# A decoder layer on one core: the feed-forward's bias moved to GpSimd, a tile for the finished sequence, new order tables

**Profile.** How to read it: one execution, slowest core, us unless ns; L and a number is a source line. 1 busy time by engine, 2 the same in 40 slices (tenths; PEclk the granted TensorE clock), 3 DMA queues, 4 the chain that set the end, 5 groups by cost and what they waited for, 6 DMA issues and landing times.

```text
span 2280.0 us, 63391 instructions
## 1 busy us (share of the span) xinstructions
PE 2047.2 (90%) x20552; PEld 1708.4 (75%) x20552; DVE 1819.7 (80%) x3584; ACT 1242.6 (55%) x2682; POOL 874.4 (38%) x1500
## 2 busy tenths in 40 slices
PE   3799999999999999999999999999999999999985
PEld 2577777777777777778777777777877777777773
DVE  4478888888888888888888888888888888888873
ACT  2255555555555555555555555555555555555551
POOL 3124334434433433443443343343344334334332
PEclk9799999999999999999999999999999999999997
DMA  7334344344344344434434434443443443444430
GB/s 138 89 104 113 105 115 115 103 115 113 102 116 109 103 115 109 113 102 113 123 102 116 104 102 116 114 109 104 118 115 103 112 113 102 116 107 110 105 90 24
DMA packets 165321, 244.81 MB, mean 107 GB/s; under 512 B 20128, under 2 KB 88464, under 8 KB 162200
## 3 DMA queue, kind: packets, MB, share of 16 engines
q1 hardware_dynamic: 163612, 244.21, 42.0%
q10 hardware_dynamic: 1664, 0.01, 0.1%
HBM read 53.13 MB, written 33.56 MB: 38 GB/s over the span
## 4 chain that ended last, share of the span: by engine, by line
PE 65%; POOL 10%; issue 9%; DVE 8%; ACT 4%; SPq 2%; DMA 2%; POOLq 1%; DVEq 0%; ACTq 0%
PE ps_misc L560 13%; PE ps_misc L546 12%; PE ps_attend L657 6%; PE ps_max L617 5%; PE ps_score L634 5%; PE ps_score L643 5%; PE ps_max L605 4%; PE ps_score L633 3%; POOL chain_t L1158 3%; PE ps_attend L675 3%; PE ps_attend L661 2%; DVE maxima_and_ident L951 2%; PE ps_misc L530 2%; POOL rstd_LN L1128 2%; PE ps_max L599 2%
## 5 line engine op out<-in xcount | busy, mean ns | idle before, releaser
L789 ACT ACTIVATE probs<-ps_score 128x384 f32<-128x384 f32 x1024 | 470.7, 493 | 279.3 <-PE ps_score L634 273.3
L951 DVE TENSOR_REDUCE maxima_and_ident<-ps_max 128x2 f32<-128x512 f32 (+1 forms) x768 | 480.6, 674 | 17.1 <-PE ps_max L605 13.0
L959 DVE TENSOR_REDUCE maxima_and_ident<-ps_max 128x4 f32<-128x480 f32 x512 | 316.0, 649 | 35.5 <-PE ps_max L617 32.9
L633 PE MATMUL ps_score<-q_stack,k_stack 128*128 128x128 f32 x1024 | 282.1, 276 | 66.8 <-ACT probs L789 59.4
L798 ACT ACTIVATE probs<-ps_score 120x512 f32<-120x512 f32 x512 | 293.4, 594 | 55.8 <-PE ps_score L643 43.9
L634 PE MATMUL ps_score<-q_stack,k_stack 128*128 128x256 f32 x1024 | 314.0, 335 | 0.0
L1164 POOL TENSOR_TENSOR res<-res,chain_n 128x512 f32<-128x512 f32 x64 | 82.0, 1281 | 580.9 <-ACT chain_n L832 580.9
L633 PEld LDWEIGHTS ps_score<-q_stack,k_stack 128*128 128x128 f32 x1024 | 195.5, 191 | 131.0 <-ACT probs L789 82.5
L643 PE MATMUL ps_score<-xq_stack,xk_stack 128*120 128x256 f32 x1024 | 231.7, 319 | 33.6 <-ACT probs L798 19.6
L1125 POOL TENSOR_SCALAR ve<-mv_LN 128x2 f32<-128x2 f32 x192 | 36.7, 191 | 538.3 <-DVE mv_LN L973 515.3
L1158 POOL TENSOR_TENSOR chain_t<-turned,chain_t 128x512 fp32r<-128x512 f32 x128 | 163.3, 1276 | 138.9 <-ACT chain_t L805 138.9
(11 more groups left out here) (148 smaller groups left out, 5131.1 us busy)
## 6 DMA issues: line engine op xcount, KB each, us to landing
k_stack<-k_nat SPq DMA_DIRECT2D x192, 256.0 KB, 3.8
q_stack<-q_nat SPq DMA_DIRECT2D x192, 256.0 KB, 5.0
xq_stack<-q_nat SPq DMA_DIRECT2D x192, 256.0 KB, 3.7
xk_stack<-scr_xk SPq DMA_DIRECT2D x192, 128.0 KB, 3.0
x_in<-in_x SPq DMA_DIRECT2D x64, 256.0 KB, 2.7
scr_xk<-k_nat SPq DMA_DIRECT2D x32, 512.0 KB, 2.9
out_y<-res SPq DMA_DIRECT2D x64, 256.0 KB, 2.2
ctx_in<-in_ctx SPq DMA_DIRECT2D x32, 240.0 KB, 3.3
```

The lines of the kernel that those rows point to most:

```text
L633: pe.matmul(bk[:, P:T], ks[:, h, P:T], qs[:, h, P:T], start=True, stop=True)
L789: act.activation(probs[:, h, :], bank_of("SCORE", i, b, h)[:, P:4 * P], ACT.Exp)\
L951: dve.tensor_reduce(o, ins, AX.X, ALU.max, negate=True).then_inc(sem("max_taken"), 1)
L959: dve.tensor_reduce(neg_max["x"][:, 4 * g:4 * g + 4, qb], bk, AX.X, ALU.max, negate=True).then_inc(sem("xmax_taken"), 1)
```

**Timings so far.**

| | us |
|---|---|
| median of 3 runs | 2280.75 (2279.62 to 2281.53) |
| the profiled execution | 2281.68, span 2280.0 |
| TensorE busy | 2047.2 (90% of the span) |
| TensorE loading weights (beside it) | 1708.4 (75%) |
| VectorE busy | 1819.7 (80%) |
| ScalarE busy | 1242.6 (55%) |
| GpSimd busy | 874.4 (38%) |

**Task.**

```python
def reference(x, ctx_1024, ...):
    x = x + attn(layernorm(x), ...)            # softmax(q k' / 4 + bias by distance, causal) v, then Wo, bo
    x = x + xattn(layernorm(x), ctx_1024, ...) # softmax(q k' / 4) v over 120 context rows, then Wo, bo
    h = layernorm(x) @ weight @ aux_weight1 @ aux_weight2
    return x + tanh(h + bias)
```

**Change tried.** The finished sequence is written to a tile of its own (`out_n`) by GpSimd's last add and stored from there; before it was added into `res` and stored from it. The tile of values `v_aug` is one instead of two. The feed-forward's bias was added by VectorE straight out of PSUM; now ScalarE copies the product out of PSUM, GpSimd adds the bias, and ScalarE's tanh follows as a stage of its own (`TANH`). The folding of biases ahead of the loop uses another bank. The tables of all engines are new: the step is cut at another place, and within it V comes behind the next sequence's first scores, LN2_T ahead of MAX_T, XQ ahead of the first scores, CTX_T behind FFN.

```diff
     "PE": (
-        ("LN2_T", -1, 0), ("XATTEND", -2, 1), ("SCORE", 0, 0), ("SCORE", 0, 1), ("XQ", -1, 0),
-        ("SCORE", 0, 2), ("SCORE", 0, 3), ("LN1_T", 1, 0), ("SCORE", 0, 4), ("SCORE", 0, 5),
-        ("XOUT_PROJ", -2, 0), ("SCORE", 0, 6), ("SCORE", 0, 7), ("K", 1, 0), ("SCORE", 0, 8),
-        ("XMAX", -1, 0), ("XMAX", -1, 1), ("XMAX", -1, 2), ("SCORE", 0, 9), ("SCORE", 0, 10),
-        ("Q", 1, 0), ("XMAX", -1, 3), ("XMAX", -1, 4), ("SCORE", 0, 11), ("CTX_T", 0, 0),
-        ("SCORE", 0, 12), ("ATTEND", 0, 0), ("SCORE", 0, 13), ("XMAX", -1, 5), ("SCORE", 0, 14),
-        ("XMAX", -1, 6), ("SCORE", 0, 15), ("XMAX", -1, 7), ("LN3_T", -2, 0), ("ATTEND", 0, 1),
-        ("XMAX_T", -1, 0), ("FFN", -2, 0), ("MAX", 1, 0), ("MAX", 1, 1), ("MAX", 1, 2),
-        ("XK", 0, 0), ("XSCORE", -1, 0), ("XSCORE", -1, 1), ("MAX", 1, 3), ("MAX", 1, 4),
-        ("XSCORE", -1, 2), ("MAX", 1, 5), ("XSCORE", -1, 3), ("MAX", 1, 6), ("XSCORE", -1, 4),
-        ("MAX", 1, 7), ("OUT_PROJ", 0, 0), ("MAX", 1, 8), ("MAX", 1, 9), ("XSCORE", -1, 5),
-        ("XV", 0, 0), ("XATTEND", -1, 0), ("XSCORE", -1, 6), ("MAX", 1, 10), ("MAX", 1, 11),
-        ("V", 1, 0), ("MAX_T", 1, 0), ("XSCORE", -1, 7),
+        ("ATTEND", 0, 0), ("SCORE", 0, 14), ("SCORE", 0, 15), ("XMAX", -1, 6), ("LN3_T", -2, 0),
+        ("XMAX", -1, 7), ("ATTEND", 0, 1), ("XMAX_T", -1, 0), ("FFN", -2, 0), ("CTX_T", 0, 0),
+        ("MAX", 1, 0), ("MAX", 1, 1), ("MAX", 1, 2), ("XSCORE", -1, 0), ("XSCORE", -1, 1),
+        ("MAX", 1, 3), ("XK", 0, 0), ("MAX", 1, 4), ("XSCORE", -1, 2), ("MAX", 1, 5),
+        ("OUT_PROJ", 0, 0), ("MAX", 1, 6), ("XSCORE", -1, 3), ("XSCORE", -1, 4), ("MAX", 1, 7),
+        ("XV", 0, 0), ("XSCORE", -1, 5), ("MAX", 1, 8), ("XATTEND", -1, 0), ("MAX", 1, 9),
+        ("XSCORE", -1, 6), ("MAX", 1, 10), ("XSCORE", -1, 7), ("MAX", 1, 11), ("LN2_T", 0, 0),
+        ("MAX_T", 1, 0), ("XATTEND", -1, 1), ("XQ", 0, 0), ("SCORE", 1, 0), ("SCORE", 1, 1),
+        ("V", 1, 0), ("SCORE", 1, 2), ("SCORE", 1, 3), ("LN1_T", 2, 0), ("SCORE", 1, 4),
+        ("SCORE", 1, 5), ("XOUT_PROJ", -1, 0), ("SCORE", 1, 6), ("SCORE", 1, 7), ("K", 2, 0),
+        ("SCORE", 1, 8), ("XMAX", 0, 0), ("XMAX", 0, 1), ("XMAX", 0, 2), ("SCORE", 1, 9),
+        ("SCORE", 1, 10), ("Q", 2, 0), ("SCORE", 1, 11), ("XMAX", 0, 3), ("XMAX", 0, 4),
+        ("XMAX", 0, 5), ("SCORE", 1, 12), ("SCORE", 1, 13),
     ),
...
     "ACT": (
-        ("SCORE", 0, 7), ("SCORE", 0, 8), ("K", 1, 0), ("SCORE", 0, 9), ("SCORE", 0, 10),
-        ("Q", 1, 0), ("CTX_T", 0, 0), ("SCORE", 0, 11), ("SCORE", 0, 12), ("SCORE", 0, 13),
-        ("SCORE", 0, 14), ("SCORE", 0, 15), ("LN3_T", -2, 0), ("XMAX_T", -1, 0), ("FFN", -2, 0),
-        ("OUT_T", 0, 0), ("XK", 0, 0), ("XSCORE", -1, 0), ("XSCORE", -1, 1), ("XSCORE", -1, 2),
-        ("XSCORE", -1, 3), ("XSCORE", -1, 4), ("XV", 0, 0), ("XSCORE", -1, 5), ("XSCORE", -1, 6),
-        ("MAX_T", 1, 0), ("V", 1, 0), ("XSCORE", -1, 7), ("LN2_T", 0, 0), ("SCORE", 1, 0),
-        ("SCORE", 1, 1), ("XQ", 0, 0), ("XOUT_T", -1, 0), ("SCORE", 1, 2), ("SCORE", 1, 3),
-        ("SCORE", 1, 4), ("LN1_T", 2, 0), ("SCORE", 1, 5), ("SCORE", 1, 6),
+        ("SCORE", 0, 13), ("SCORE", 0, 14), ("SCORE", 0, 15), ("LN3_T", -2, 0), ("XMAX_T", -1, 0),
+        ("CTX_T", 0, 0), ("FFN", -2, 0), ("OUT_T", 0, 0), ("XSCORE", -1, 0), ("XSCORE", -1, 1),
+        ("TANH", -2, 0), ("XK", 0, 0), ("XSCORE", -1, 2), ("XSCORE", -1, 3), ("XSCORE", -1, 4),
+        ("XSCORE", -1, 5), ("XSCORE", -1, 6), ("XSCORE", -1, 7), ("XV", 0, 0), ("LN2_T", 0, 0),
+        ("MAX_T", 1, 0), ("XQ", 0, 0), ("SCORE", 1, 0), ("SCORE", 1, 1), ("XOUT_T", -1, 0),
+        ("SCORE", 1, 2), ("SCORE", 1, 3), ("V", 1, 0), ("LN1_T", 2, 0), ("SCORE", 1, 4),
+        ("SCORE", 1, 5), ("SCORE", 1, 6), ("SCORE", 1, 7), ("SCORE", 1, 8), ("K", 2, 0),
+        ("SCORE", 1, 9), ("SCORE", 1, 10), ("SCORE", 1, 11), ("Q", 2, 0), ("SCORE", 1, 12),
     ),
...
     "DVE": (
-        ("MAX", 0, 8), ("LN2", -1, 0), ("MAX", 0, 9), ("MAX", 0, 10), ("MAX", 0, 11),
-        ("XATTEND", -2, 0), ("LN1", 1, 0), ("LN2_T", -1, 0), ("XATTEND", -2, 1), ("XATTEND", -2, 2),
-        ("XATTEND", -2, 3), ("XQ", -1, 0), ("LN1_T", 1, 0), ("XOUT_PROJ", -2, 0), ("LN3", -2, 0),
-        ("XMAX", -1, 0), ("XMAX", -1, 1), ("K", 1, 0), ("XMAX", -1, 2), ("XMAX", -1, 3),
-        ("Q", 1, 0), ("XMAX", -1, 4), ("CTX_T", 0, 0), ("ATTEND", 0, 0), ("XMAX", -1, 5),
-        ("XMAX", -1, 6), ("XMAX", -1, 7), ("LN3_T", -2, 0), ("ATTEND", 0, 1), ("ATTEND", 0, 2),
-        ("FFN", -2, 0), ("ATTEND", 0, 3), ("MAX", 1, 0), ("MAX", 1, 1), ("MAX", 1, 2),
-        ("MAX", 1, 3), ("MAX", 1, 4), ("XK", 0, 0), ("MAX", 1, 5), ("MAX", 1, 6), ("MAX", 1, 7),
-        ("OUT_PROJ", 0, 0),
+        ("MAX", 1, 0), ("CTX_T", 0, 0), ("MAX", 1, 1), ("MAX", 1, 2), ("MAX", 1, 3), ("MAX", 1, 4),
+        ("MAX", 1, 5), ("XK", 0, 0), ("OUT_PROJ", 0, 0), ("LN2", 0, 0), ("MAX", 1, 6),
+        ("MAX", 1, 7), ("MAX", 1, 8), ("MAX", 1, 9), ("MAX", 1, 10), ("MAX", 1, 11),
+        ("XATTEND", -1, 0), ("LN2_T", 0, 0), ("LN1", 2, 0), ("XATTEND", -1, 1), ("XATTEND", -1, 2),
+        ("XATTEND", -1, 3), ("XQ", 0, 0), ("LN1_T", 2, 0), ("XOUT_PROJ", -1, 0), ("LN3", -1, 0),
+        ("XMAX", 0, 0), ("XMAX", 0, 1), ("K", 2, 0), ("XMAX", 0, 2), ("XMAX", 0, 3), ("XMAX", 0, 4),
+        ("XMAX", 0, 5), ("Q", 2, 0), ("ATTEND", 1, 0), ("XMAX", 0, 6), ("XMAX", 0, 7),
+        ("LN3_T", -1, 0), ("ATTEND", 1, 1), ("ATTEND", 1, 2), ("ATTEND", 1, 3),
     ),
     "POOL": (
-        ("RES_BIAS", -2, 0), ("LN3", -2, 0), ("FFN", -2, 0), ("OUT_T", 0, 0), ("LN2", 0, 0),
-        ("X_BIAS", 1, 0), ("LN1", 2, 0), ("XOUT_T", -1, 0),
+        ("LN1", 2, 0), ("XOUT_T", -1, 0), ("LN3", -1, 0), ("FFN_BIAS", -1, 0), ("OUT_T", 1, 0),
+        ("FFN", -1, 0), ("X_BIAS", 2, 0), ("LN2", 1, 0), ("RES_BIAS", 0, 0),
     ),
...
-        v_aug = [sb(f"v_aug{p}", [P, NB, H * VW + HD]) for p in range(2)]
+        v_aug = sb("v_aug", [P, NB, H * VW + HD])
+        out_n = sb("out_n", [P, NB, D])
...
-                sp.dma_start(out[seq(i, b)].rearrange("(a p) d -> p a d", p=P), res[b % 2][:, :, :])\
-                    .then_inc(sem(f"stored{b % 2}"), 16)
+                sp.dma_start(out[seq(i, b)].rearrange("(a p) d -> p a d", p=P), out_n[:, :, :])\
+                    .then_inc(sem("stored"), 16)
...
             def take_v(i, b, _):
                 wait(act, "V_pe", 1, i, b, 1)
-                wait(act, "attended", 2, i, b - 1)
-                act.activation(v_aug[b % 2][:, :, 0:H * VW].rearrange("p a (h w) -> p a h w", w=VW)[:, :, :, 0:HD],
+                wait(act, "attended", 2, i, b)
+                act.activation(v_aug[:, :, 0:H * VW].rearrange("p a (h w) -> p a h w", w=VW)[:, :, :, 0:HD],
                                bank_of("V", i, b)[:, :].rearrange("p (a h w) -> p a h w", a=NB, w=HD),
                                ACT.Copy).then_inc(sem("v_taken"), 1)
...
+            def take_ffn(i, b, _):
+                wait(act, "FFN_pe", 1, i, b, 1)
+                act.activation(chain_n[:, :, :], blocks(bank_of("FFN", i, b)), ACT.Copy).then_inc(sem("ffn_taken"), 1)
+
             def tanh(i, b, _):
-                wait(act, "ffn_taken", 1, i, b, 1)
+                wait(act, "ffn_biased", 1, i, b, 1)
                 act.activation(chain_n[:, :, :], chain_n[:, :, :], ACT.Tanh).then_inc(sem("tanh_done"), 1)
...
             def residual1(i, b, _):
                 wait(dve, "OUT_PROJ_pe", 1, i, b, 1)
                 wait(dve, "x_biased", 1, i, b, 1)
-
-                v = 16 * (b // 2)
-                if not isinstance(i, int) or v > 0:
-                    dve.wait_ge(sem(f"stored{b % 2}"), v if isinstance(i, int) else 16 * i + v)
+                wait(dve, "out_ready", 1, i, b - 1)
                 dve.tensor_tensor(res[b % 2][:, :, :], blocks(bank_of("OUT_PROJ", i, b)),
                                   x_in[b % 2][:, :, :], ALU.add).then_inc(sem("res1_done"), 1)
 
...
-            def ffn_bias(i, b, _):
-                wait(dve, "FFN_pe", 1, i, b, 1)
-                bk = blocks(bank_of("FFN", i, b))
-                dve.tensor_tensor(chain_n[:, :, :], bk,
-                                  bo["ffn"][:, :].unsqueeze(1).to_broadcast([P, NB, D]), ALU.add)\
-                    .then_inc(sem("ffn_taken"), 1)
...
+            def ffn_bias(i, b, _):
+                wait(pool, "ffn_taken", 1, i, b, 1)
+                pool.tensor_tensor(chain_n[:, :, :], chain_n[:, :, :],
+                                   bo["ffn"][:, :].unsqueeze(1).to_broadcast([P, NB, D]), ALU.add)\
+                    .then_inc(sem("ffn_biased"), 1)
+
             def finish(i, b, _):
                 wait(pool, "tanh_done", 1, i, b, 1)
-                pool.tensor_tensor(res[b % 2][:, :, :], res[b % 2][:, :, :], chain_n[:, :, :], ALU.add)\
+                wait(pool, "stored", 16, i, b)
+                pool.tensor_tensor(out_n[:, :, :], res[b % 2][:, :, :], chain_n[:, :, :], ALU.add)\
                     .then_inc(sem("out_ready"), 1)
 
```

**Effect.** Change in run time: -3.0%.

The changed kernel takes 2212.81 us (2210.55 to 2213.74, four runs); beside it on the same chip the kernel before took 2280.91 us. The ratio is 0.9703, with an interval of 0.9691 to 0.9714: 68 us less, 3.0%, where 2263 us, 18 less, had been forecast. The profiled execution has a span of 2210.7 us.

What follows compares the result with a forecast made beforehand. TensorE bounds the steady part; only its idle time, some 2.4 us per sequence, can be won. Gains of 0.1 + 0.2 us per sequence times 60, about 18 us, less 1.5 us at the end: 2263 us, range 2215 to 2300.

Steps and rivals of the forecast that it cites:

- The waits behind the exponentials stay.: TensorE's scores waiting behind ScalarE's exponentials, 59.4 us in all: predicted to stay, with no gain counted.
- The exchange around the values' projection: TensorE: 0.6 us waits behind ScalarE's values copy go, new VectorE wait of 0.4 to 0.5 us; gain 0.1 us per sequence.
- its two terms: The gains summed per sequence: 0.1 us from the exchange of TensorE's waits, 0.2 us from the bias leaving VectorE.
- the term that it had put at nothing: TensorE's waits behind ScalarE's exponentials, 59.4 us for the scores, said to stay.
- The bias, put at a gain of 0.2 us per sequence: Feed-forward's bias, 0.68 us, leaves VectorE; GpSimd's subtraction ends near 1010.2 instead of 1010.92; TensorE keeps 0.2 us.
- the two ways that the prediction named: What hangs on the bias leaving VectorE: the first maxima, and the output projection, which needs GpSimd's 1.28 us subtraction.
- The way to the other side: VectorE's maxima run late into second LayerNorm's transpose: 0.3 us more per sequence, 19 us, 2300 us; slower given 0.26.

**Why the prediction was right on the side and wrong on the size.**

The prediction was 2263 us, between 2215 and 2300, from two gains per sequence: 0.2 us from the bias and 0.1 us from an exchange of waits around the values' projection. The kernel took 2212.8 us.

The main cause of the 68 us is the new order of the lists together with the tile of the finished sequence. With both but the bias left on VectorE the kernel takes 2230.3 us, 0.9792 of the kernel before; the bias on GpSimd brings the last 17.5 us, to 0.9703.

- **"The waits behind the exponentials stay."** This is the step that failed: a term put at nothing, without a look at what made it. TensorE waited 59.4 us for the exponentials of the scores, and 19.6 us for those of the cross scores; after the change it waits 3.5 and 1.7. The 59.4 us were no lack of ScalarE's throughput (it is busy 55% of the time) but the order of its list. Two PSUM banks hold scores. The cross query's projection stood between the second and third score, so its copy (0.84 us) and the copy of the cross heads (0.63 us) stood ahead of the third exponential in ScalarE's list, and the fifth score needs that for its bank. The change puts the cross query ahead of the first score; with this order around the first scores alone, in the kernel before, the wait fell to 3.1 us. The place of the cross query is not all: with the old order there put back into the changed kernel the wait stayed at 3.6 us, hidden under a wait of 2.05 us per sequence for the first LayerNorm's tile just ahead of the fifth score. The prediction read the total of the wait but not which exponential it was and what stood ahead of it. The 17.9 us of the cross scores are not needed for the gain: with them still there (19.3 us) the old tables with three moves out of the new ones (told below) and the tiles came to 0.9787, bias on VectorE.

- **The exchange around the values' projection, put at a gain of 0.1 us per sequence: by the waits it cost 0.3.** The 39.6 us behind ScalarE's copy of the values, 0.6 us per sequence, went, as said. In their place the prediction put 0.4 to 0.5 us per sequence for VectorE's maxima and transpose. The trace has 15.1 us for the transpose and 42.7 us more than before for the tile that GpSimd normalises in the second LayerNorm, together 57.8 us, 0.9 us per sequence. The wait on GpSimd hangs on the second LayerNorm's moments, not on the last maxima. So the forecast of a gain was in part luck: its two terms, as measured, are 17.5 us won and 18.2 lost, and the gain came from the term that it had put at nothing.

- **What makes the reordering pay was not in the prediction.** The order around the first scores alone, in the kernel before, took the scores' wait down to 3.1 us and yet cost 2.8% (2341.7 us): TensorE then waited 135.3 us in all for the second LayerNorm's normalised tile. With the output projection and the moments of the LayerNorm earlier, and the tiles, it was 2300.9 us, since TensorE now waited 85.3 us for VectorE to take maxima that stood in a row. With those maxima spread between other work as well it was 2233.3 us. So the three moves belong together: the first alone loses 2.8%, the first two with the tiles still 0.8%, all three with the tiles gain 2.1%. Whether the three need the tiles, and which of the smaller edits that came with the second move (the order of two of VectorE's and of two of GpSimd's entries), was not tried.

- **The tile of the finished sequence was left out of the sum.** It removes no work. It takes the store off the tile that the first residual (VectorE's add behind the self attention) writes two sequences later. With the store reading the residual tile again, and at its old place in SyncE's list, the changed kernel takes 2412.7 us and VectorE waits 143.9 us for the store; the new tables without it, bias on VectorE, take 2369.6 us, with 107.3 us of that wait. The kernel before needed no such tile, since its last add ended early: at 1009.68 us, 3.5 us ahead of the first residual at 1013.16, and its trace has no wait for the store. Whether the tile would bring something in the kernel before by itself was not run; no wait there asks for it.

- **The bias, put at a gain of 0.2 us per sequence: right, 0.27 us measured, and only here.** Undoing it costs 17.5 us in the changed kernel (20 us by the two ratios to the kernel before, which is 0.31 us per sequence), and the weight loads wait longer for VectorE's maxima. That is one of the two ways that the prediction named; the other, GpSimd's earlier subtraction ahead of the output projection, does not show: TensorE's wait for it is 8.0 us in the changed kernel and 7.5 without the move. In the old tables the same move costs 3.5%, through the store, and 0.4% with the tiles; there the wait for the cross exponentials is 34.3 us instead of 19.6, with ScalarE's copy and tanh now among them. That these two are the reason was not tried apart. That ScalarE copies at all follows from a rule of the Trainium skill ("Trainium Kernel Development and Optimization", Key Constraints): GpSimd cannot access PSUM. No run here shows that.

- **The way to the other side**, VectorE's maxima late into the second LayerNorm's transpose and 2300 us, did not come in the change, but a loss of this kind is real: with the first two moves only TensorE waits 85.3 us for VectorE to take maxima and 29.9 us more ahead of the maxima's transpose, and the kernel takes 2300.9 us.

In sum 118.6 us of named waits of TensorE (59.4, 19.6 and 39.6) became 5.2, and 57.8 us of new ones stand against them, with 11.7 us more for the queries' transfer and 5.8 for the cross query's subtraction. All its idle time together fell by 40.3 us, from 232.8 to 192.5. The other 29 us of the 69 by which the span fell are busy time of the same products, which the trace draws longer after a pause; how these 29 us divide among the waits is not shown.

**What to carry to other kernels.**

A wait for an engine that is only half busy can be a question of its list: find the very instruction that was waited for, and what stood ahead of it, before calling the wait fixed. A piece of work moved away from a gap was perhaps hiding another chain there; ask which operand is due next, and move its producers too, on every engine's list. And before lengthening the way to a store, look at who writes the tile that it reads: a tile of its own cost no instruction here, and taking it away lost 200 us.

**What the runs showed of the hardware.**

The granted clock of TensorE fell in the loop of some of the kernels that waited: over 600 to 930 us it was 0.94 of full speed in the change without the tile and 0.96 in the new tables without tile and bias move, and 1.00 with the bias back on VectorE and the tile in place. These are means; 1.00 is the upper of the clock's two levels, 2.4 GHz, and what is missing was spent at 1.2. In the change without the tile TensorE stood still twice in a sequence, and after the second pause the clock was at the lower level; its four transposes took 1.12 us there, 0.65 us at 1023.00 of the changed kernel:

```profile
1036.19 0.41 PE L597 MATMUL ps_max<-k_stack,q_stack 127*128 127x128 bf16 x4 [1.34 <-DVE maxima_and_ident L955]
...
1038.80 1.12 PE L528 MATMUL ps_misc<-maxima_and_ident,chain_n 128*128 128x128 f32 x4 [1.01 <-POOL chain_n L1135]
```

The columns are those of the busy time by stretch, the granted clock the third from the end:

```profile
1038.50:1041.50 3.00, 2.71 (x21) 1.52 (x21) 2.16 (x5) 0.74 (x2) 1.48 (x2) 0.50 0.00 0
```

The length of a pause alone does not say whether the clock falls: with the order around the first scores put back into the change, TensorE paused for some 2 us once in every sequence, and the mean was 0.98; with two of the three moves it paused for 1.33 us once in every sequence, and the mean was 1.00. Where the clock fell, a wait cost more than its own length. Without the tile the span grew by 206 us, of which TensorE was idle for 83 and took 123 longer over the same products; with the order put back, at 0.98, it grew by 129, of which 93 idle and 35 in the products. How much of the 123 is the clock was not separated.
